# Deformable stage: hat products on GpSimd, output products in 64x64 quadrants

## The edit

The hat products move from VectorE to GpSimd, in the order first half, second half of the pixels; VectorE's adds follow that order, one to a tap. The hats are formed half by half as well, 16 ScalarE instructions of 1008 elements in place of 8 of 2016. The two buffers of products alternate, so product s waits for add s - 2. The output product of a pair, one 128x128 block-diagonal matrix before, becomes two 64x64 blocks; the two images of the odd pairs change places in the output, the residual input and the final transfer, so that the four blocks of two pairs lie in four different quadrants of the array. Residual loads and stores become four transfers each.

```diff
@@ -862,7 +862,7 @@
         R = 3 * KP
         TAPS = [(ty, tx) for ty in range(5) for tx in range(5)]
         NTAPS, HALVES = len(TAPS), PAIRS // 2
-        HATS, FARS, MASKED, SUMS = 8, 4, 6, 18
+        HATS, FARS, MASKED, SUMS = 16, 4, 6, 18
         HALF = CC // 2
 
         with semaphores(nc, "loaded", "zeroed") as (loaded, zeroed), nc.Block() as block:
@@ -882,13 +882,20 @@
         with semaphores(nc, *names) as sems, nc.Block() as block:
             (xn_in, xr_in, om_mm, kept, hats, far_s, masked, zeroed, multiplied, summed,
              spread, gathered, out_mm, added, written) = sems
-            X_IN = x_in.rearrange("(j b) c h w -> (b c) j (h w)", b=2)
+            X_IN = x_in.rearrange("(j b) c h w -> b c j (h w)", b=2)
+            T_OUT = m.t.rearrange("j (b c) n -> b c j n", b=2)
+
+            def half(h):
+                return slice(HALF * h, HALF * h + HALF)
 
             def offset_bank(c, r):
                 return m.bank[4 + (R * c + r) % 2][:, 0:CC]
 
             def out_bank(j):
-                return m.bank[6 + j // 2][:, 256 * (j % 2):256 * (j % 2) + CC]
+                return m.bank[6 + j % 2][:, 256 * (j // 2):256 * (j // 2) + CC]
+
+            def image(b):
+                return slice(64 * b, 64 * b + 64)
 
             @block.sync
             def _(sp):
@@ -898,18 +905,26 @@
                     sp.dma_start(xn[:, :, :], m.xn[:, :, CC * c:CC * c + CC].rearrange("j p n -> p j n"))\
                       .then_inc(xn_in, 16)
 
+                def load_images(c):
+                    for b in range(2):
+                        for odd in range(2):
+                            sp.dma_start(xr[image(b ^ odd), odd:PAIRS:2, :], X_IN[b, :, odd:PAIRS:2, CC * c:CC * c + CC])\
+                              .then_inc(xr_in, 16)
+
                 load_normed(0)
-                sp.dma_start(xr[:, :, :], X_IN[:, :, 0:CC]).then_inc(xr_in, 16)
+                load_images(0)
                 load_normed(1)
                 for c in range(NCH):
                     if c + 2 < NCH:
                         load_normed(c + 2)
                     sp.wait_ge(added, PAIRS * (c + 1))
-                    sp.dma_start(m.t[:, :, CC * c:CC * c + CC].rearrange("j p n -> p j n"), o[:, :, :])\
-                      .then_inc(written, 16)
+                    for b in range(2):
+                        for odd in range(2):
+                            sp.dma_start(T_OUT[b, :, odd:PAIRS:2, CC * c:CC * c + CC], o[image(b ^ odd), odd:PAIRS:2, :])\
+                              .then_inc(written, 16)
                     if c + 1 < NCH:
-                        sp.dma_start(xr[:, :, :], X_IN[:, :, CC * (c + 1):CC * (c + 1) + CC]).then_inc(xr_in, 16)
-                sp.wait_ge(written, 16 * NCH)
+                        load_images(c + 1)
+                sp.wait_ge(written, 64 * NCH)
 
             @block.gpsimd
             def _(pool):
@@ -917,6 +932,15 @@
                     if c >= 2:
                         pool.wait_ge(spread, NTAPS * (c - 1))
                     pool.memset(tap[:, c % 2, :, :, :], 0.0).then_inc(zeroed, 1)
+                    for s in range(SUMS):
+                        h, k = divmod(s, KP)
+                        if k == 0:
+                            pool.wait_ge(masked, MASKED * c + 3 * (h + 1))
+                            pool.wait_ge(hats, HATS * c + 8 * (h + 1))
+                        if SUMS * c + s >= 2:
+                            pool.wait_ge(summed, SUMS * c + s - 1)
+                        pool.tensor_tensor(prod[:, :, half(s % 2)], hy[:, k // 3, :, half(h)], hx[:, k % 3, :, half(h)], ALU.mult)\
+                            .then_inc(multiplied, 1)
 
             @block.tensor
             def _(pe):
@@ -945,15 +969,16 @@
 
                 def out(n):
                     c, i = divmod(n, NTAPS)
-                    for j in range(PAIRS):
-                        if j % 2 == 0:
-                            pe.wait_ge(gathered, HALVES * n + j // 2 + 1)
-                            if i == 0 and c >= 1:
-                                pe.wait_ge(added, PAIRS * (c - 1) + j + 2)
-                        mm = pe.matmul(out_bank(j), m.wout, g[:, n % 2, j, :], start=(i == 0 and j % 2 == 0),
-                                       stop=(i == NTAPS - 1 and j % 2 == 1))
-                        if j % 2 == 1:
-                            mm.then_inc(out_mm, 1)
+                    for a in range(HALVES):
+                        pe.wait_ge(gathered, HALVES * n + a + 1)
+                        if i == 0 and a == 0 and c >= 1:
+                            pe.wait_ge(added, PAIRS * c)
+                        for odd in range(2):
+                            for b in range(2):
+                                mm = pe.matmul(out_bank(2 * a + odd)[image(b ^ odd), :], m.wout[image(b), image(b)],
+                                               g[image(b), n % 2, 2 * a + odd, :], start=(i == 0 and a == 0),
+                                               stop=(i == NTAPS - 1 and a == HALVES - 1))
+                        mm.then_inc(out_mm, 1)
 
                 for c in range(2):
                     for r in range(R):
@@ -980,30 +1005,28 @@
                         act.activation(d[:, r, :], offset_bank(c, r), ACT.Identity, bias=m.omb[:, r:r + 1])\
                            .then_inc(kept, 1)
 
-                def hat(c):
+                def hat(c, s):
                     act.wait_ge(kept, R * (c + 1))
                     if c >= 1:
-                        act.wait_ge(multiplied, SUMS * c)
+                        act.wait_ge(multiplied, SUMS * (c - 1) + KP * (s + 1))
                     for a, (h, dd) in enumerate(((hy, dy), (hx, dx))):
-                        done = HATS * c + 4 * a
-                        act.activation(h[:, 1, :, :], dd, ACT.Abs).then_inc(hats, 1)
-                        act.activation(h[:, 0, :, :], dd, ACT.Relu, scale=-1.0).then_inc(hats, 1)
-                        act.activation(h[:, 2, :, :], dd, ACT.Relu).then_inc(hats, 1)
+                        done = HATS * c + 8 * s + 4 * a
+                        act.activation(h[:, 1, :, half(s)], dd[:, :, half(s)], ACT.Abs).then_inc(hats, 1)
+                        act.activation(h[:, 0, :, half(s)], dd[:, :, half(s)], ACT.Relu, scale=-1.0).then_inc(hats, 1)
+                        act.activation(h[:, 2, :, half(s)], dd[:, :, half(s)], ACT.Relu).then_inc(hats, 1)
                         act.wait_ge(hats, done + 1)
-                        act.activation(h[:, 1, :, :], h[:, 1, :, :], ACT.Identity, bias=m.ones[:, 0:1], scale=-1.0)\
+                        act.activation(h[:, 1, :, half(s)], h[:, 1, :, half(s)], ACT.Identity, bias=m.ones[:, 0:1], scale=-1.0)\
                            .then_inc(hats, 1)
 
                 keep(0)
                 for c in range(NCH):
-                    hat(c)
+                    hat(c, 0)
+                    hat(c, 1)
                     if c + 1 < NCH:
                         keep(c + 1)
 
             @block.vector
             def _(dve):
-                def half(h):
-                    return slice(HALF * h, HALF * h + HALF)
-
                 def reach(c, h):
                     dve.wait_ge(kept, R * (c + 1))
                     if FARS * c + 2 * h:
@@ -1016,26 +1039,20 @@
                     dve.tensor_tensor(far[:, 0:1], far[:, 0:1], far[:, 1:2], ALU.max).then_inc(far_s, 1)
 
                 def weigh(c, k, h):
-                    dve.wait_ge(hats, HATS * c + 4)
+                    dve.wait_ge(hats, HATS * c + 8 * h + 4)
                     dve.tensor_tensor(hy[:, k, :, half(h)], hy[:, k, :, half(h)], mask[:, :, half(h)], ALU.mult)\
                        .then_inc(masked, 1)
 
-                def multiply(c, k, h):
-                    if k == 0:
-                        dve.wait_ge(masked, MASKED * (c + 1))
-                        dve.wait_ge(hats, HATS * (c + 1))
-                    if SUMS * c + 2 * k:
-                        dve.wait_ge(summed, SUMS * c + 2 * k - 1 + h)
-                    dve.tensor_tensor(prod[:, :, half(h)], hy[:, k // 3, :, half(h)], hx[:, k % 3, :, half(h)], ALU.mult)\
-                       .then_inc(multiplied, 1)
-
-                def add(c, k, h):
+                def add(c, s):
+                    h, k = divmod(s, KP)
                     ky, kx = k // 3, k % 3
-                    if k == 0:
+                    if s == 0:
                         dve.wait_ge(zeroed, c + 1)
-                    dve.wait_ge(multiplied, SUMS * c + 2 * k + h + 1)
+                    dve.wait_ge(multiplied, SUMS * c + s + 1)
+                    if k:
+                        dve.wait_ge(summed, SUMS * c + s)
                     at = tap[:, c % 2, ky:ky + 3, kx:kx + 3, half(h)]
-                    dve.tensor_tensor(at, at, prod[:, :, half(h)].rearrange("p (a b) n -> p a b n", a=3), ALU.add)\
+                    dve.tensor_tensor(at, at, prod[:, :, half(s % 2)].rearrange("p (a b) n -> p a b n", a=3), ALU.add)\
```

(19 more changed lines are left out.)

## What the kernel has to compute

```python
x = x + _L0_conv_ref(_gn(x), value_w, value_b, om_w, om_b, out_w, out_b)
    # inside _L0_conv_ref, per pixel, group and one of P = 9 sampling points:
val = xp @ value_w.T + value_b
om = xp @ om_w.T + om_b            # offsets dx, dy and a mask for each point
acc = w00 * gather(h0i, w0i) + w01 * gather(h0i, w0i + 1) + w10 * gather(h0i + 1, w0i) + w11 * gather(h0i + 1, w0i + 1)
out = (acc * mask[..., None]).sum(axis=4)
out = core @ out_w.T + out_b       # core is out, reshaped to 64 channels
```

## Where the time went without the edit

| what | value |
|---|---|
| median of 3 runs | 27,905.07 us (27,893.52 to 27,910.26) |
| profiled execution: its time, its span | 27,903.66 us, 27,901.9 us |
| deformable stage | memset at 173.1 us to the last results at about 1,385 us |
| window 330:410 us, busy | PE 70.37, DVE 78.57, ACT 25.15, POOL 3.38 us |
| window 1300:1390 us, busy | PE 76.04, DVE 55.34, ACT 0.00, POOL 0.00 us |
| granted TensorE clock in the two windows | 1.00 and 1.00 of full speed |
| DVE `L563` (a mask, 2432 elements), 64 times in all | 1468 / 1485 / 7490 ns min / median / max |

### Its profile

One profiled execution on the slowest core, in us unless ns is written; L12 is line 12 of the kernel. 1 busy time (PEld: TensorE's weight loads), 2 busy tenths in 40 slices (PEclk: granted clock), 3 DMA queues, 4 the chain that ended last, 5 costly groups with the idle time before them and its releaser, 6 DMA issues. The chain is left out here.

```text
span 27901.9 us, 613843 instructions
## 1 busy us (share of the span) xinstructions
PE 24099.2 (86%) x191088; PEld 10911.1 (39%) x191089; DVE 25206.7 (90%) x142022; ACT 23366.7 (84%) x31097; POOL 21435.1 (77%) x8698
## 2 busy tenths in 40 slices
PE   6879898989889898888759889898889898989858
PEld 4634343434334343333334334343334343434322
DVE  7979999999999999999779999999999999999975
ACT  2269999989899899999639899999999999989923
POOL 0059898989889898888519889898889898979800
PEclk8989999999999999999969999999999999999979
DMA  1010000000000000000110000000000000000020
GB/s 54 16 71 7 7 7 6 7 7 6 6 7 7 6 7 7 6 7 7 34 59 7 6 7 6 7 7 7 6 7 7 7 7 6 7 7 6 7 71 36
DMA packets 125925, 385.98 MB, mean 14 GB/s; under 512 B 25012, under 2 KB 83396, under 8 KB 110088
## 3 DMA queue, kind: packets, MB, share of 16 engines
q1 hardware_dynamic: 119016, 323.80, 3.5%
q10 hardware_dynamic: 2432, 12.85, 0.1%
HBM read 207.58 MB, written 129.00 MB: 12 GB/s over the span
## 5 line engine op out<-in xcount | busy, mean ns | idle before, releaser
L245 POOL TENSOR_SCALAR Z<-S,M 128x2432 uint8<-128x2432 f32 (+1 forms) x3136 | 20128.0, 6426 | 2038.0 <-PE banks L348 1666.0
L521 DVE MAX8 C<-S 128x8 f32<-128x112 f32 x89600 | 19362.3, 284 | 1134.2 <-issue 557.4
L433 ACT COPY S<-banks 128x896 f32<-128x896 f32 (+1 forms) x12800 | 10291.6, 820 | 689.4 <-issue 479.0
L463 ACT ACTIVATE W<-banks 128x1024 f32<-128x1024 f32 (+1 forms) x9524 | 9777.5, 1027 | 665.2 <-PE banks L348 579.8
L339 PE MATMUL banks<-Q,K 99*128 99x512 bf16 (+2 forms) x22550 | 6210.1, 359 | 1379.3 <-ACT W L463 724.4
L301 PE MATMUL banks<-K,Q 96*128 96x448 bf16 x22400 | 6357.9, 360 | 952.3 <-ACT W L463 417.6
L384 PE MATMUL banks<-W,V 128*32 128x512 f32 (+1 forms) x45100 | 6438.5, 550 | 113.0 <-ACT W L466 78.1
L348 PEld LDWEIGHTS banks<-NEG,Z 128*128 128x128 fp8e4 x61142 | 4118.6, 98 | 1864.6 <-issue 46.3
L348 PE MATMUL banks<-NEG,Z 128*128 128x128 bf16 (+1 forms) x61142 | 4764.4, 218 | 0.0
L339 PEld LDWEIGHTS banks<-Q,K 99*128 99x128 bf16 (+1 forms) x22550 | 1610.1, 98 | 5906.0 <-ACT S L433 2460.3
L442 ACT ACTIVATE ZA<-S,M 128x704 bf16<-128x704 f32 (+1 forms) x3200 | 2880.7, 900 | 177.3 <-DVE M L553 177.3
(11 more groups left out here) (225 smaller groups left out, 14968.2 us busy)
## 6 DMA issues: line engine op xcount, KB each, us to landing
K<-k_parts SPq DMA_DIRECT2D x130, 147.0 KB
Q<-q_parts SPq DMA_DIRECT2D x130, 147.0 KB
q_parts<-pj_parts SPq DMA_DIRECT2D x24, 784.0 KB, 4.8
k_parts<-pj_parts SPq DMA_DIRECT2D x24, 784.0 KB, 8.7
V<-v_rows SPq DMA_DIRECT2D x130, 112.5 KB, 7.5
v_rows<-pj_vt SPq DMA_DIRECT2D x8, 1800.0 KB, 15.1
att<-OS SPq DMA_DIRECT2D x772, 18.0 KB
K<-k_parts SPq DMA_DIRECT2D x130, 98.0 KB
```

What stands on the lines that cost most here:

```text
L245: pool.tensor_scalar(mask_at(tile)[0:rows, :].bitcast(U8), m.S[0:rows, slot(tile), 0:SPLIT], m.M8[0:rows, side(i), t, 31:32], None, ALU.is ...
L433: act.copy(m.S[0:rows, slot(tile), at:at + CW * w].rearrange("p (a n) -> p a n", a=w), m.AB[0:rows, pair(score_at[a]):pair(score_at[a]) + ...
L463: ins = act.activation(m.W[:, e % 4, 0:n_banks, :], m.AB[:, b:b + n_banks, :], ACT.Exp)
L521: ins = dve.max(m.C[0:rows, tile % 2, TOP_AT + k:RANKED:CHUNKS], m.S[0:rows, slot(tile), CHUNK * k:CHUNK * k + CHUNK])
```

## Measured

The kernel now needs 0.75% more time.

The changed kernel took 28,110.0 us (median of 4 runs, 28,103.6 to 28,116.3), the kernel before 27,901.8 us (4 runs): ratio 1.0075, 95% interval 1.0057 to 1.0092, or 208 us more. The profiled execution took 28,107.5 us with a span of 28,105.7 us.

A forecast was written before the change was run, and what follows sets the result against it. VectorE was taken to pace the deformable stage, its adds alternating with GpSimd's products; +47 us in thirteen chunks, +23 less about 5 in the first and -7 in the last made +58 us: 27,963 us, range 27,665 to 28,040.

The forecast's parts named there:

- The change acts in the deformable stage, 173 to 1385 us.: Whole kernel: only the deformable stage, paced by VectorE, changes; no time was entered for anything behind it.
- An add waits out GpSimd's product: Deformable stage: VectorE's add and GpSimd's product, both reading SBUF, exclude each other; free overlap would give 27,670 us.
- The product at about 2.3 us, the tap at 3.5: Deformable stage: a GpSimd product costs about 2.3 us; with a 1.2 us add a slot takes 3.5 us, against 3.30.
- The sum for the stage: Deformable stage: +47 us in chunks, +23 less about 5 at the first chunk, -7 at the last; +58 us.
- +47 in thirteen chunks: Thirteen chunks of the deformable stage: 18 slots each lose 0.2 us, 3.6 us more per chunk, +47 us.
- +18 in the first preparation: First chunk: 36 instructions of 40.3 us become 18 x 3.5 = 63 us, +23, less about 5 for an earlier start.
- -7 in the last chunk: Last chunk, paced by TensorE at 2.30 us a tap: quadrants cut output products, the loop holds at about 2.0, -7 us.
- The chunk term: Deformable stage: only gathers overlap products, so 18 x 0.2 = 3.6 us more per chunk, times 13, +47 us.
- The quadrants gain nothing in mid-stage and 7 us in the last chunk: TensorE's output products: four quadrants at once cut their 1.78 us a tap, counted only in the last chunk, -7 us.

## Looking back

### Why the prediction was wrong

It forecast 27,963 us, slower by 58 us. The kernel was slower, but 28,110 us lies outside the range of 27,665 to 28,040.

**The main cause of the 208 us was no part of the sum.** 154 of them were lost behind the deformable stage, in attention code that the change does not touch. The change leaves VectorE 70 instructions fewer ahead of that code, and with the code standing 70 instructions earlier VectorE stalls for 2.2 to 3.1 us at eight of the attention loop's 48 places in place of one, each time the branch there skips the recount of top-32 candidates: 111 times in place of 14. From the branches to VectorE's next instructions passed 356 us in all in place of 130. With 70 one-element memsets put back ahead of attention, the changed kernel took 27,967.3 us against 27,917.8 for the kernel before on the same chip, 49.5 us more. With 70 VectorE instructions fewer and nothing else of the change, the kernel before took 28,101.5 us, 184 more. Its profiled execution lost 161 us behind the stage, with long skips at the same eight places, and 35 us in the stage, where instructions had been merged to leave 70 out. The step that failed is the prediction's first: "The change acts in the deformable stage, 173 to 1385 us." It put everything behind the stage at nothing, without a reason, and that term measured +154 us.

What a long skip waits for is shown less well. In the changed kernel's records a transfer of 8,192 bytes of instructions begins inside each of the 111 long gaps (two in one of them), 0.68 us behind the branch at the median, and VectorE resumes 1.75 to 2.06 us after its start; where the next instruction came at once, the next such transfer began 1.14 us behind the branch at the median, when VectorE had long gone on. That is a correlation, and the records don't say which engine's instructions a transfer brings. The Trainium skill's page "Runtime: NRT & Kernel Launch", in "Instruction fetch mechanics", says that a taken branch whose target isn't in the window of instructions on hand has to wait for a fetch of the target's page. The trace agrees, in that only skips were long, that each went with a transfer, and that moving the code alone moves them. Which position makes a place slow stays open: seven of the eight slow places skip the same 157 instructions as fast ones do, and shifts other than 70 were not tried.

**An add waits out GpSimd's product: right.** The prediction expected that an add and a product would not run at once. It argued this from a VectorE mask that took 7.49 us beside GpSimd's, and it held for an instruction with two SBUF operands: adds of 1.2 us took 2.49 at the median beside products that read two tensors. With memsets of about the same total length in place of the products, under the same semaphores, an add took 1.20 us and a tap (one of the 25 steps of a chunk) 2.40 us, and the stage was 291 us shorter. That GpSimd reads SBUF beside VectorE's adds is thus what kept the stage from gaining. The Trainium skill's page "SBUF — State Buffer", in "SBUF: two separate sides", states it so: a VectorE instruction with two SBUF inputs and a GpSimd instruction that reads SBUF hold a shared pair of ports in turn, each for its whole length. The trace agrees, down to the gather, which has one input in SBUF and stayed at 1.14 us.

**The product at about 2.3 us, the tap at 3.5: right.** They measured 2.33 and 3.47 us (3.30 before). The sum for the stage was +58 us: +47 in thirteen chunks, +18 in the first preparation, -7 in the last chunk. It measured +49.8 us: about +38 in the thirteen, +19.0 in the first preparation (first tap's weights at 268.5 us, 249.5 before) and -7.4 in the last chunk, whose taps went from 2.30 us to 1.93.

**The chunk term came near in part by luck.** It had 18 taps of a chunk lose 0.2 us each, 3.6 us. In the trace fifteen of them went from 3.30 to 3.48 us at the mean, +2.7. One tap went from 3.30 to 6.72 us, +3.4, because the first products meet the last mask products there: two of these took 5.73 us in place of 2.3, a wait that the sum left out. Against that, three of the eighteen taps, the first two and the last, took only 2.2 to 2.9 us, together -2.0: a product was in the way of their add in part or not at all. And the tap before the first add, which has one mask product left in place of two, took 2.4 us, -0.9. The wait and these gains, all of them left out of the sum, nearly cancelled: a chunk went from 82.8 us to 85.7 at the mean of the middle twelve, 2.9 us more.

**The quadrants gain nothing in mid-stage and 7 us in the last chunk: right.** Alone, with the products on VectorE, they shortened TensorE's output work from 1.78 to 0.99 us a tap and the stage by 8.7 us, 7.4 of them in its last chunk, while a tap in mid-stage stayed at 3.30 us. The granted clock fell from 0.96 to 0.82 in mid-stage with them, and the stage was no longer for it.

### What to carry to other kernels

When a loop with skipped code stands behind the place of a change, count what the change adds to or takes from each engine's instructions ahead of it: here 70 instructions fewer cost three times what the change did in its own stage, and 70 idle ones, which put the code back where it had stood, gave it back. That another amount of padding would help, or that padding helps elsewhere, is not shown. Compare the parts of the span that the change does not touch before looking for the cause in those that it does. Work moved from VectorE to GpSimd runs beside VectorE only as far as their SBUF reads don't meet: here each product of 2.33 us was in the way of an add of 1.2 us. The product and the add in turn made a tap of 3.47 us, of which only the gathers overlapped the product; two gathers (1.06 us) and two instructions (2.24 us) one after the other on VectorE had made 3.30.

### What the runs showed of the hardware

- After a branch over the same 157 instructions VectorE's next instruction starts 0.13 us or 2.2 to 2.8 us later, by where VectorE's code stands. At a slow place every pass that skips is slow (12 to 16 of 16), and no pass that runs the instructions is.
- GpSimd is held up by VectorE as well: a product that began while a mask product ran on VectorE took 3.28 us in place of 2.33.
- The mean duration of the `MAX8` is no measure of such a loss. It was 305 ns after the change, 284 before, and 278 in the kernel before with 70 instructions fewer, which stalled just as often as the changed one; from one start to the next it was 184 ns at the median in all three.
- Memsets on GpSimd, which read nothing, left an add of two SBUF operands at 1.20 us.
